# Which engine copies the turned probabilities of unit 0, and which those of unit 1

**Trace summary.** The page is one execution under the profiler, slowest core; times in us unless marked ns, Lnnn a source line. Parts: engine busy times, 40 slices in busy tenths (PEclk is TensorE's granted clock), DMA queues, the critical chain, the costliest instruction groups (busy, mean ns, idle before and its releaser), DMA issues.

```text
span 84.5 us, 1981 instructions; the slowest of 8 cores (82.0 to 84.5 us)
## 1 busy us (share of the span) xinstructions
PE 77.0 (91%) x718; PEld 50.3 (60%) x718; DVE 57.7 (68%) x172; ACT 58.0 (69%) x87; POOL 43.2 (51%) x69
## 2 busy tenths in 40 slices
PE   4997999987979899999989899999999899999970
PEld 1323547465858687777787698766576544534540
DVE  1446179087988985957398887946948697866930
ACT  1424272899869666959877596889889599887110
POOL 7837966498999333335749809250200850263600
PEclk9999999999999999999999999999555899999997
DMA  0860499989899810000000000000000000000011
GB/s 22 169 125 23 107 278 190 366 285 178 214 378 348 274 62 8 0 0 4 8 0 0 0 0 8 0 0 0 0 0 0 0 0 12 0 0 0 8 31 31
DMA packets 4082, 6.60 MB, mean 78 GB/s; under 512 B 372, under 2 KB 1704, under 8 KB 4072
## 3 DMA queue, kind: packets, MB, share of 16 engines
q1 hardware_dynamic: 3760, 6.32, 26.7%
q10 hardware_dynamic: 312, 0.15, 0.8%
HBM read 6.29 MB, written 0.18 MB: 77 GB/s over the span
## 4 chain that ended last, share of the span: by engine, by line
PE 66%; ACT 12%; DVE 9%; issue 4%; DMA 3%; POOL 2%; DVEq 0%; ACTq 0%; POOLq 0%
PE m_bank L924 11%; PE e_bank L913 11%; PE e_bank L1132 8%; PE s_bank L1060 7%; PE s_bank L901 7%; ACT kept L458 5%; DMA x_all<-in_x_keys 3%; DVE kept L577 3%; PE s_bank L1041 2%; PE e_bank L861 2%; ACT probs_t L468 2%; PE s_bank L981 2%; ACT kq_full L453 2%; POOL rstd L313 2%; PE m_bank L1088 2%
## 5 line engine op out<-in xcount | busy, mean ns | idle before, releaser
L577 DVE CUSTOM_DVE_ANT_0 kept<-s_bank,strip 128x512 f32<-128x512 f32 x32 | 21.4, 687 | 7.7 <-PE s_bank L901 6.9
L913 PE MATMUL e_bank<-const_sb,kept 128*128 128x128 f32 x128 | 19.3, 275 | 0.9 <-ACT kept L458 0.9
L518 ACT ACTIVATE hid<-e_bank 128x1024 f32<-128x1024 f32 (+1 forms) x17 | 16.0, 982 | 2.6 <-PE e_bank L1132 2.5
L913 PEld LDWEIGHTS e_bank<-const_sb,kept 128*128 128x128 f32 x128 | 14.8, 140 | 4.3 <-issue 1.0
L458 ACT ACTIVATE kept<-kept,lowest 128x512 f32<-128x512 f32 x24 | 16.6, 723 | 0.5 <-DVE lowest L577 0.5
L901 PE MATMUL s_bank<-k_pack,q_rows 128*128 128x512 f32 x24 | 11.6, 483 | 0.0
L364 POOL TENSOR_SCALAR kept<-kept,lowest 128x512 f32<-128x512 f32 x8 | 5.6, 694 | 9.4 <-DVE lowest L577 9.3
L924 PE MATMUL m_bank<-probs_t,v_ext 128*32 128x128 f32 x256 | 9.7, 275 | 0.6 <-ACT probs_t L468 0.6
L1132 PEld LDWEIGHTS e_bank<-h_pack,w_pack 64*128 64x128 f32 x64 | 5.2, 201 | 6.1 <-issue 2.5
L1132 PE MATMUL e_bank<-h_pack,w_pack 64*128 64x256 f32 x64 | 8.4, 347 | 0.3 <-ACT hid L518 0.2
L924 PEld LDWEIGHTS m_bank<-probs_t,v_ext 128*32 128x32 f32 x256 | 7.4, 109 | 2.1 <-issue 1.7
(11 more groups left out here) (167 smaller groups left out, 130.5 us busy)
## 6 DMA issues: line engine op xcount, KB each, us to landing
strip<-bias_rows SPq DMA_DIRECT2D x7, 514.0 KB, 9.9
small_sb<-in_small SPq DMA_DIRECT2D x1, 739.5 KB, 16.9
strip<-bias_rows SPq DMA_DIRECT2D x2, 257.0 KB, 3.7
w_raw<-in_w_rows SPq DMA_DIRECT2D x1, 512.0 KB, 16.0
fir<-in_fir SPq DMA_DIRECT2D x1, 128.2 KB, 3.9
x_all<-in_x_keys SPq DMA_DIRECT2D x1, 128.0 KB, 2.5
x_all<-in_x_keys ACTq DMA_DIRECT2D x1, 128.0 KB, 4.0
wqk_sb<-in_wqk SPq DMA_DIRECT2D x1, 128.0 KB, 3.9
```

The lines of the kernel that those rows point to most:

```text
L518: nc.scalar.activation(hid[t][:, cp, 2 * ep:2 * ep + 2, parts, :].rearrange("p e a q -> p a e q"), e_bank[n % 2][:].rearrange("p (a e q) - ...
L577: nc.vector.tensor_tensor_reduce(out=kept[:, n % KEPT, a, :], in0=s_bank[r % RINGS][:], in1=strip[:, 2 * p + a, t:t + S], scale=1.0, scala ...
L913: last = nc.tensor.transpose(e_bank[e % 2][:, (a * KT + j) * 128:(a * KT + j + 1) * 128], kept[:, n % KEPT, a, j * 128:(j + 1) * 128], ident)
```

**Starting point.**

| | before |
|---|---|
| median of 3 runs (lowest to highest) | 86.81 us (86.56 to 87.44) |
| the profiled execution's own time | 86.25 us |
| its span on the slowest core (all cores) | 84.5 us (82.0 to 84.5) |
| TensorE busy | 77.0 us, 91% |
| ScalarE busy | 58.0 us, 69% |
| VectorE busy | 57.7 us, 68% |
| GpSimd busy | 43.2 us, 51% |
| VectorE's copies of turned units (L595), 4 of 1,024 columns | 1,220 ns each |
| ScalarE's plain copies of turned units (L468), 7 | 1,011 ns each |
| ScalarE's exponentials (L458), 24 | 723 ns each |
| VectorE's score additions (L577), 32 | 687 ns each |

**Task.**

```python
logits = einsum('bihd,bjhd->bhij', q, k) * scale + pos_bias
attn = softmax(logits, axis=-1)
out = einsum('bihj,bjhd->bihd', attn, v) @ Wout.T      # indices shortened
x = x + out
...
w = softmax(t @ expert_emb); topw, topi = top_k(w, 2)
hmid = gelu(t @ W1[e] + b1[e]); eo = hmid @ W2[e] + b2[e]
x = x + (sum of the two chosen eo, weighted) @ Wo + bo
```

**Change tried.** The list of units whose turned probabilities VectorE copies has unit 0 in place of unit 1; ScalarE copies all others. The counts on the semaphores follow from the same list. The copies keep their places relative to their unit in each engine's order: VectorE's copy of unit 0 stands after the score addition of unit 2's first head, and ScalarE's copy of unit 1 after unit 2's second exponential.

```diff
@@ -36,7 +36,7 @@
 SHIFTED = [7, 9, 11, 13]
 SLOT = {step: n for n, step in enumerate(PAIR_TILES)}
 RINGS, KEPT, TURNED = 3, 8, 6
-BY_VECTOR = [1, 3, 5, 14, 15]
+BY_VECTOR = [0, 3, 5, 14, 15]
```

**After the run.** The kernel now needs 1.2% more time.

| | before | after |
|---|---|---|
| median of 4 runs each (lowest to highest) | 86.69 us (86.56 to 87.44) | 88.22 us (87.59 to 89.18) |
| ratio after to before, 95% interval | | 1.0118 (1.006 to 1.0177) |
| the profiled execution's own time | 86.25 us | 87.59 us |
| its span on the slowest core (all cores) | 84.5 us (82.0 to 84.5) | 85.8 us (82.8 to 85.8) |
| TensorE, ScalarE, VectorE busy on that core | 77.0, 58.0, 57.7 us | 76.6, 58.0, 57.9 us |

What follows compares the result with a forecast made beforehand. ScalarE's exponentials and copies were taken to bound the kernel until about 28 us, then TensorE. A new 0.70 us wait less a 0.27 us wait gave +0.43 us, so 86.81 + 0.4 = 87.2 us, range 86.5 to 87.8.

Steps and rivals of the forecast that it cites:

- ScalarE hangs on VectorE in this stage, and TensorE's first weighted sum on ScalarE: Until about 28 us, the chain of waits was said to run through ScalarE's exponentials and copies to TensorE's weighted sums.
- ScalarE would wait 0.70 us for the displaced addition: At unit 2's second exponential: VectorE's 1.22 us copy pushes the score addition's end to 20.33, leaving ScalarE idle 0.70 us.
- The 0.27 us wait at unit 3 goes away, net +0.43 us: At unit 3's second exponential VectorE is ahead, so its wait goes: +0.70 - 0.27 = +0.43 us at unit 2's copy.
- Nothing behind gives the delay back: After the first weighted sum, ScalarE's three exponentials, the next sum and a TensorE without idle time recover none of it.
- The strongest way to over 1%, a longer second wait of ScalarE for TensorE: Later sums delay unit 4's copy another 0.5 us: about 87.8 us; slower by over 1% had chance 0.20.
- VectorE's total work is the same and off the chain: Over the whole kernel, VectorE's total work was said to stay unchanged and to lie off the chain of waits.
- The size, +0.4 us and 86.5 to 87.8 us, most likely within 1%: Whole kernel: 86.81 + 0.4 = 87.2 us, range 86.5 to 87.8; chance within 1% 0.72.

**Why the prediction was right about the loss and short of its size.**

The main cause of the loss is the place of VectorE's copy in its order. (The stretch below is the time on one core from its last key projection to the first weighted sum: 9.04 us before, 9.36 us after.) Unit 0 is turned just when VectorE has done the first of unit 2's two score additions, so its copy goes ahead of the second, and ScalarE, now without a copy of its own to do at that moment, waits 0.60 us for it. A wait of 0.27 us at unit 3 goes away, and the first weighted sum comes 0.33 us later on six of eight cores. Moving VectorE's copy behind both additions, with nothing else changed, took 0.71 us out of that stretch (9.36 to 8.65 us); moving ScalarE's copy of unit 1 into the gap brought it back to 9.02 us, the value of before.

- **ScalarE hangs on VectorE in this stage, and TensorE's first weighted sum on ScalarE**: right. After the change the chain of waits runs over exactly these pieces: VectorE's copy, the displaced addition, ScalarE's exponentials and copies, the weighted sum.
- **ScalarE would wait 0.70 us for the displaced addition**: right in kind, 0.60 us measured. I had laid full durations end to end, but VectorE starts an instruction about 0.09 us before the record of the last one ends: copy to addition was 22.26 - 21.13 = 1.13 us and not 1.22. Counted from the last key projection, ScalarE came free 0.06 us later than I had put it (4.76 and not 4.70 us) and the row minimum came 0.04 us earlier (5.36 and not 5.40 us), together the 0.10 us. The Trainium skill, "PSUM — Partial Sum Buffer", section "Engine vs sequencer instructions", says that ScalarE's and VectorE's queues are strictly first in, first out; the trace agrees: TensorE had the scores of the displaced addition done at 21.04 us, and the addition stayed behind the copy, which ran from 21.13 us.
- **The 0.27 us wait at unit 3 goes away, net +0.43 us**: right, so the net is 0.60 - 0.27 = +0.33 us.
- **Nothing behind gives the delay back**: right. From the first weighted sum to the end, seven of eight cores took 58.8 to 58.9 us before and seven after. The two others are a core before with a spell of half granted clock (60.5 us) and a core after that waited 0.82 us for bias rows at 32.9 us (59.6 us).
- **The strongest way to over 1%, a longer second wait of ScalarE for TensorE**: did not happen. ScalarE waits 0.66 us for the sum in both kernels, as both sides moved alike.
- **VectorE's total work is the same and off the chain, and beyond the displaced addition it was given no price**: this is the step that missed. ScalarE's copy of unit 0 was not only work; it filled the time in which VectorE might be late with unit 2, and VectorE had 0.50 us of idle time of its own ahead of unit 3, which the copy now takes. With VectorE held up by 1.77 us in both kernels, by two additions whose results nothing reads, 1.17 us reached TensorE before the change and 1.75 us after it, and the change cost 0.90 us in place of 0.33. What each of the two slacks is worth alone no run parts. Bias rows that land late do this by themselves: after the change they made VectorE 0.89 us late on one core, all of it arrived, and its stretch was 1.22 us longer than before. My range had no term for this.
- **The size, +0.4 us and 86.5 to 87.8 us, most likely within 1%**: short. The first comparison gave a ratio of 1.0118 (1.006 to 1.0177), about +1.0 us, which is 87.7 us by the ratio, near the upper end of the range; the plain median of 88.22 us is above it, and a loss of over 1% had the smaller chance, 0.20. A second comparison of the same two kernels, with 12 and 29 runs, gave 1.0034 (0.9987 to 1.0081), about +0.3 us. That it meets the 0.33 us of the traces so closely is partly luck, as its interval runs from -0.1 to +0.7 us. The whole first 1.0 us is therefore not shown to be a fixed cost. What is shown is 0.33 us of the stretch with the rows on time and 0.90 us with VectorE 1.77 us late. How the rest of the first 1.0 us divides between late rows and chance in the starts of the cores stays open. The starts did differ: in the two profiled runs the slowest cores' last key projections lay 2.70 us apart, in code that the change doesn't touch. After the change three cores ran their first pair of key projections in 1.95 us, where the other five took 1.04 to 1.27 us and all eight before 1.08 to 1.38 us; these three have the three latest last key projections (16.78 to 17.63 us, against 14.62 to 16.20 us), and two of them have the longest spans.

**What to carry to other kernels.**

When a copy moves between two engines, the total work of each tells little: look which instruction it displaces and who waits for that one. Put a copy that nobody needs soon behind all the work that another engine waits for; here that order was worth 0.71 us, on the way to the first weighted sum, without moving any work from one engine to another. An engine's own work at a moment when its supplier may be late is slack, and so is the supplier's idle time behind that moment; taking them away makes the kernel feel a late transfer in full, as here 0.89 of 0.89 us; compare such changes from a landmark on each core, as the slowest core's time mixes in other delays.

**What the runs showed of the hardware.**

From the last key projection to the first weighted sum the cores agree to 0.01 us in the trace before: 9.03 or 9.04 us on all eight. Ahead of them they don't, and part of it is TensorE. On the slowest core after the change it stood idle for 1.51 us for the filters' load, and for the next microseconds its matmuls took twice their time, though the granted clock of the stretch 8 to 11 us reads 1.00. The timeline of that core:

```profile
6.74 1.07 PE L823 MATMUL s_bank<-fir,taps_h 64*32 64x256 f32 x6 [1.51 <-DMA fir<-in_fir]
...
10.72 1.95 PE L861 MATMUL e_bank<-xn_t,wk_rows 128*128 128x512 f32 x2
...
13.24 1.02 PE L861 MATMUL e_bank<-xn_t,wk_rows 128*128 128x512 f32 x2
```

Two pairs of the same matmuls took 1.95 and then 1.02 us; on the slowest core before, where the wait for that load was 0.19 us, the first pair took 1.13 us. Two other cores after the change, with waits of 1.29 and 1.09 us for that load, show 1.95 us as well; the other five, with waits of 0.17 to 1.05 us, do not. The factor is about that of the two levels of the clock, 1.2 and 2.4 GHz, but the record of the clock doesn't show a fall, so the cause is argued and not shown. The Trainium skill, "TensorE: Matmul & The Clock Gate", section "Part 1: The HAM clock gate", says that a monitor sets the rate by how busy TensorE has been of late; the idle time ahead of the slow matmuls fits it.

Two additions of 256 columns with both inputs in SBUF, put into VectorE's order in both kernels, took far longer than the 256-column addition from PSUM (L562), 0.41 us: the first 1.16 to 1.18 us on fifteen of sixteen cores and 0.97 us on the other, the second 0.95 or 0.96 us. GpSimd ran additions of its own meanwhile, and its 256-column one (L349) took 0.91 to 0.93 us in place of 0.74. Both engines were slower together; no run had VectorE's two additions without GpSimd's beside them, so the cause is not shown.
